# Image 1's residual, statistics, normalisation and pooling placed behind image 0's sampling

**Trace summary.** The page is one execution under the profiler, slowest core; times in us unless marked ns, Lnnn a source line. Parts: engine busy times, 40 slices in busy tenths (PEclk is TensorE's granted clock), DMA queues, the critical chain, the costliest instruction groups (busy, mean ns, idle before and its releaser), DMA issues.

```text
span 222.9 us, 2742 instructions; the slowest of 8 cores (217.1 to 222.9 us)
## 1 busy us (share of the span) xinstructions
PE 198.0 (89%) x1018; PEld 116.5 (52%) x1018; DVE 160.4 (72%) x314; ACT 93.2 (42%) x157; POOL 12.4 (6%) x20
## 2 busy tenths in 40 slices
PE   0789997999799859799999999999998999899792
PEld 0524576557247548734665864468884244244230
DVE  2441574957985999597693971445998899999973
ACT  2036676136062844815037962001011546547410
POOL 8000000000000001001200000000001000000000
PEclk9999999999999975799999999999999999999978
DMA  5994000000000000000000000000000000000004
GB/s 118 282 309 155 0 0 1 0 3 1 0 3 0 0 0 0 3 0 3 0 1 0 3 0 3 3 3 0 0 0 1 0 0 0 3 1 0 6 37 151
DMA packets 3491, 6.09 MB, mean 27 GB/s; under 512 B 848, under 2 KB 1808, under 8 KB 3472
## 3 DMA queue, kind: packets, MB, share of 16 engines
q1 hardware_dynamic: 3472, 5.85, 8.6%
HBM read 4.80 MB, written 1.05 MB: 26 GB/s over the span
## 4 chain that ended last, share of the span: by engine, by line
PE 51%; DVE 26%; issue 7%; ACT 7%; DMA 4%; SPq 2%; POOL 0%; POOLq 0%; DVEq 0%; ACTq 0%
PE psO L632 13%; PE psN L958 6%; PE psO L597 5%; PE psN L597 4%; PE psN L754 4%; DMA pwT<-in_pwT 4%; DVE xc L1589 3%; PE psO L699 3%; DVE GQt L1877 2%; PE psM L609 2%; PE psN L774 2%; PE psN L718 2%; DVE GTs L1902 2%; ACT xn L1134 2%; PE psN L686 2%
## 5 line engine op out<-in xcount | busy, mean ns | idle before, releaser
L632 PE MATMUL psO<-samp,w 128*128 128x512 f32 x72 | 33.2, 600 | 0.0
L754 PE MATMUL psN<-GQt,xq 64*128 64x144 f32 x192 | 18.2, 330 | 3.8 <-DVE GQt L1877 2.2
L632 PEld LDWEIGHTS psO<-samp,w 128*128 128x128 f32 x72 | 12.8, 190 | 13.2 <-issue 12.3
L754 PEld LDWEIGHTS psN<-GQt,xq 64*128 64x128 f32 x192 | 15.2, 216 | 7.0 <-issue 4.5
L1305 ACT ACTIVATE samp<-psN,vec 128x512 f32<-128x512 f32 x20 | 13.6, 687 | 9.3 <-PE psN L958 9.3
L1098 ACT ACTIVATE samp<-psN 128x576 f32<-128x576 f32 x24 | 14.7, 647 | 5.2 <-PE psN L754 4.9
L1134 ACT ACTIVATE xn<-x,gst 128x1024 f32<-128x1024 f32 x4 | 5.0, 1253 | 21.7 <-DVE gst L1471 21.7
L557 POOL TENSOR_TENSOR gst<-gst,neg_half 128x1 f32<-128x1 f32 x8 | 5.3, 660 | 144.4 <-DVE gst L1451 144.4
L800 PE MATMUL psN<-img,w 128*128 128x512 f32 x28 | 13.1, 605 | 0.2 <-DVE img L1732 0.2
L1877 DVE STREAM_TRANSPOSE GQt<-GTs 128x576 f32<-128x576 f32 x16 | 12.2, 768 | 0.1
L1902 DVE TENSOR_TENSOR GTs<-hf 128x576 f32<-128x576 f32 x16 | 11.7, 735 | 0.1
(11 more groups left out here) (209 smaller groups left out, 380.1 us busy)
## 6 DMA issues: line engine op xcount, KB each, us to landing
w<-in_w SPq DMA_DIRECT2D x2, 576.0 KB, 7.8
out<-yout SPq DMA_DIRECT2D x4, 256.0 KB, 2.1
x2p<-in_r SPq DMA_DIRECT2D x1, 576.0 KB, 9.9
xin<-in_x SPq DMA_DIRECT2D x2, 256.0 KB, 3.1
xin<-in_x SPq DMA_DIRECT2D x1, 512.0 KB, 6.5
tab<-in_tab SPq DMA_DIRECT2D x1, 430.0 KB, 6.1
kh_w<-in_kh SPq DMA_DIRECT2D x1, 320.0 KB, 7.8
kv_w<-in_kv SPq DMA_DIRECT2D x1, 320.0 KB, 7.9
```

The source lines that it names most:

```text
L632: last = mm(dst[:, h, :], wgt[:, k, :], rhs(h, k), start=(k == 0), stop=(k == K9 - 1))
L754: last = mm(pair(s, u)[:, g, :].rearrange("p (k r c) -> p k r c", k=K9, c=SW)[:, :, :, cols], xQ[rows, t, a, e, :], w[rows, e, :, :, cols] ...
```

**Old kernel.**

| what | value |
|---|---|
| time, median of 3 runs | 222.92 us |
| profiled execution: its own time | 224.68 us |
| profiled execution: span of the slowest core (core 2) | 222.9 us |
| spans of all cores | 217.1 to 222.9 us |
| mean granted clock of a core | 0.965 to 0.987 |
| PE, DVE, ACT busy | 198.0, 160.4, 93.2 us |
| image 1's first-layer residual, VectorE (L1802) | 1.21 us |
| its two statistics (L1423), between tiles | 0.65 and 0.69 us |
| its normalisation, ScalarE (L1134) | 1.24 us |
| its pooling, VectorE (L424 to L429) | 1.29, 1.29, 1.23, 1.23 us |
| last copies of blocks before image 1's sampling, ScalarE (L1098) | 119.60 to 120.68 us |

**Computes.**

```python
x = x + _L0_conv_ref(_gn(x), ...)   # deformable sampling, depthwise and pointwise conv
x = x + _L1_conv_ref(_gn(x), ...)   # the layer that the change touches
x = x + _L2_conv_ref(_gn(x), ...)   # 3x3 conv with binarised weights
x = x + _L3_conv_ref(_gn(x), ...)   # separable attention

def _gn(v, G=32, eps=1e-05):        # mean and variance over 4 channels and the image
    ...
    return ((g - m) / jnp.sqrt(s + eps)).reshape(v.shape)

def _L1_conv_ref(x, off_w, off_b, mod_w, mod_b, w, b):
    xp = avg_pool3(x)
    offset = conv2d(xp, off_w, off_b, STRIDE, PAD)
    mask = 2.0 * jax.nn.sigmoid(conv2d(xp, mod_w, mod_b, STRIDE, PAD))
    return deform_conv2d(xp, offset, mask, w, b)   # bilinear, 9 taps with own offsets, then 3x3 weights
```

**Modification.** On VectorE the table `between` goes, and the same work stands behind the last tile of image 0, ahead of pooling. ScalarE normalises image 1 behind its last copy of image 0. On TensorE the group mean moves from the sampling into the convolution's first half, image 1's offset products from the first half into the second, and the blocks and the far flag's product later. VectorE keeps the far flag one tile earlier, and ScalarE's copies of blocks stand in one order for both images.

```diff
--- before.py
+++ after.py
@@ -745,8 +745,6 @@
 
                         pe.wait_ge(om2_ready, since(om2_ready, 2))
                         pe.wait_ge(far_ready, since(far_ready, 1))
-                    if s == 0 and u == 7:
-                        group_mean("L1B")
                     w = GQt[(TILES * s + n) % RING]
                     for a in range(SIDES):
                         for g in range(2):
@@ -893,8 +891,13 @@
                         pe.wait_ge(q_smp_sb, since(q_smp_sb, STEPS * (s + 1)))
 
 
+                    def second_offsets():
+                        offsets(3, 3, 27)
+                        blocks(1, (0, 1))
+                        doubles(1)
+
+
                     def second_parts():
-                        lower_half()
 
                         pe.wait_ge(pooled_ready, since(pooled_ready, 2))
                         offset_parts(3, img[1], w1off)
@@ -902,12 +905,12 @@
 
                     pe.wait_ge(q_smp_sb, since(q_smp_sb, STEPS * s + THREE))
                     if s == 0:
-                        hooks = {(0, 4): second_parts, (0, 6): lambda: offsets(3, 3, 27), (0, 7): lambda: doubles(1),
-                                 (1, 1): lambda: blocks(1, (0, 1)),
-                                 (1, 3): lambda: blocks(1, (2, 3)), (1, 5): lambda: blocks(1, (4, 5)),
+                        hooks = {(1, 0): lower_half, (1, 2): second_parts, (1, 4): second_offsets,
+                                 (1, 5): lambda: blocks(1, (2, 3)), (1, 6): lambda: blocks(1, (4, 5)),
                                  (1, 7): lambda: blocks(1, (6, 7))}
                         if not general:
-                            hooks[1, 4] = far
+                            hooks[0, 2] = lambda: group_mean("L1B")
+                            hooks[1, 8] = far
                         conv(psO[0], w1, samples, hooks)
                     else:
                         hooks = {(0, 5): lambda: group_mean("L2A")}
@@ -1230,8 +1233,7 @@
                     if s:
                         parts(3)
                         strips(1)
-                    else:
-                        blocks(0, range(2))
+                    blocks(s, range(2))
 
                     act.wait_ge(om2_ready, since(om2_ready, s + 1))
                     for e in range(PAIRS):
@@ -1239,12 +1241,12 @@
                         ins = nc.scalar.activation(of_pair, om2[:, e, 2].rearrange("p (t g k) -> p g t k", g=2, k=K9),
                                                    ACT.Sigmoid)
                     ins.then_inc(mask_ready, 1)
+                    blocks(s, range(2, 4))
                     if s == 0:
-                        blocks(0, range(2, 4))
 
                         act.wait_ge(conv_ready, since(conv_ready, 2))
                         copy(x[1][:], psT.rearrange("p b c -> p (b c)")).then_inc(conv_copied, 1)
-                    blocks(s, range(0 if s else 4, TILES))
+                    blocks(s, range(4, TILES))
 
                     act.wait_ge(distances_ready, since(distances_ready, s + 1))
                     nc.scalar.activation(hats4[:, 1], hats4[:, 1], ACT.Abs).then_inc(unsigned_ready, 1)
@@ -1287,13 +1289,12 @@
                         for u in range(STEPS):
                             t, e = ORDER[u // PAIRS], u % PAIRS
 
-                            if s == 0 and u == 11:
-                                normalise("L1B")
-
                             act.wait_ge(q_smp, since(q_smp, STEPS * s + u + 1))
                             c0 = SW * (t // 2)
                             copy(taps[:, t % 2, e::PAIRS, :, :, c0:c0 + SW].rearrange("p g k r c -> p g (k r) c"),
                                  pair(s, u).rearrange("p g (e c) -> p g e c", c=SW)).then_inc(q_smp_sb, 1)
+                        if s == 0:
+                            normalise("L1B")
                 normalise("L2A")
 
 
@@ -1883,17 +1884,12 @@
                             own.step(v_.tensor_tensor(x, x, mask_of(s, 1), ALU.mult))
                             own.settle()
 
-                        between = {2: second_added, 3: lambda: half_stats("L1B", 0), 4: lambda: half_stats("L1B", 1),
-                                   5: lambda: end_stats("L1B"), 7: lambda: affine_var("L1B"), 8: lambda: affine_scale("L1B")}
                         hy, hx = ([h.rearrange("p t e k b -> p t (e k) b") for h in t] for t in (hy4, hx8))
                         for n in range(TILES + 1):
+                            if s and n == TILES // 2 - 1:
+                                keep_flag()
                             if n == TILES // 2:
-                                if s:
-                                    keep_flag()
-
                                 odd_hats()
-                            if s == 0 and n in between:
-                                between[n]()
                             if n < TILES:
                                 o = TILES * s + n
                                 if o >= GQS:
@@ -1907,6 +1903,10 @@
                                 transposed(0)
                             elif n > 1:
                                 transposed(n - 1)
+                        if s == 0:
+                            second_added()
+                            stats("L1B")
+                            affine("L1B")
                     if s == 0:
                         for part in range(4):
                             pool_rows(1, part)
```

**After the run.** The kernel now needs 1.0% less time.

The kernel took 220.67 us, median of 11 runs (218.98 to 221.85), against 222.92 us before; the ratio is 0.990 with a 95% interval of 0.986 to 0.993. So it is faster by 2.25 us. In the second comparison it was 220.49 against 222.90 us, ratio 0.989 (0.986 to 0.992).

A forecast was written before the change was run, and what follows sets the result against it. No single engine was taken to bound the kernel around the change. VectorE's earlier last tile of image 1 (minus 3.1 us) and TensorE following sooner (minus 1.6) summed to minus 4.7; forecast 218.5 us, range 216.6 to 221.0.

The forecast's parts named there:

- The clock: Image 0's sampling: tiles every 1.36 us against 1.25 us of TensorE work, so the clock likely holds.
- The forecast's other branch: If the clock still falls in image 0's sampling, that core keeps 2 to 3 us of it; kernel about 221.
- The end of image 0's sampling: Sampling of image 0 ends at 88.2 us instead of 95.1.
- VectorE's last tile at 86.9: VectorE's last tile of image 0 ends near 86.9 us instead of 90.4.
- The series from the moved work to the offset products: After image 0's sampling: statistics to 89.9, scale 92.3, normalisation 93.7, pooling 98.8; offset products still start at 98.6 us.
- Image 1's first tile product: Start of image 1's sampling: stays at 114.2 us.
- blocks and hats end near 117: Before image 1's sampling: eleven convolution steps instead of four done; blocks and hats ready before VectorE wants them.
- VectorE's last tile of image 1: End of image 1's sampling on VectorE: from 129.0 to 125.9 us, minus 3.1.
- The term that failed: End of image 1's sampling: TensorE follows VectorE's last tile by 1.3 us, not 2.9; minus 1.6.
- everything behind is shifted: All that follows image 1's sampling moves earlier by the sum, minus 4.7 us.
- A slower kernel through a clock that falls in both samplings: Image 1's sampling ends at 134 us instead of 131.9; kernel 225; chance of slower 0.04.

The follow-up runs named there:

- second comparison: The unchanged kernel after, run once more beside the shorter pooling series, against the kernel before at 222.90 us; 220.49 us, ratio 0.989 (0.986 to 0.992).

**Why the gain was forecast, and why it is half of what was forecast.**

The main cause of the measured gain: with image 1's work out from between its tiles, image 0's sampling ends earlier and, on most cores, no longer at half clock, so TensorE can start image 0's convolution 5.9 us earlier (19.27 instead of 25.17 us after a common event, VectorE's copy of image 0's doubled offsets, on the slower cores). The new order gives TensorE that convolution to do while image 1 is normalised and pooled. Of the 5.9 us 2.7 are given back, mostly as waits of TensorE, and image 1's convolution starts 3.2 us earlier (58.80 instead of 61.99). Both parts are needed: with image 1's work moved and TensorE's order kept, the kernel was 1.7% slower than before (interval 0.8 to 2.5%); with TensorE's new order, the block order and the earlier flag, and the work left between the tiles, it was 1.2% slower (0.6 to 1.9%).

The 3.2 us in terms, for the cores that started at 25.17; the first term is measured with the work left between the tiles:

| term | us | from |
|---|---|---|
| the clock at 1.00 in image 0's sampling | -1.63 | 61.99 to 60.36, with filler products in TensorE's idle gaps and nothing moved |
| image 0's sampling without image 1's work in it, at full clock | -4.27 | convolution start 23.54 to 19.27 |
| more time between the two convolution starts, mostly waits of TensorE | +2.71 | 39.53 us instead of 36.82, of which idle 2.64 instead of 0.58 |
| sum | -3.19 | 61.99 to 58.80 |

The last two terms show that the change moves the bound. In the kernel before, TensorE took 36.8 us from one convolution start to the next on every core (23.54 to 60.34, 25.17 to 61.99) and was idle for 0.58 of them. After, it takes 39.5 us, and with one of image 1's four pooling additions left out, so that its offset products came 1.13 us earlier, the stage ended 1.13 us earlier.

Point by point:

- The clock. The forecast was that it likely holds, because the tiles come faster. Before, it fell in image 0's sampling on all eight cores; after, on two of eight, and in a second profile on none. Before, TensorE was busy 1.25 of the 4 us from 76 to 80 us on core 2, fell soon after and ran at 0.50, 1.2 GHz; after, on core 0, it was busy 2.36 of the 4 us at the same place behind the common event and stayed at 1.00, 2.4 GHz. That the idle gaps were the cause before is shown by the filler products: with six of them the clock held on all cores. The busy time doesn't tell the cores after apart: cores 5 and 7 were busy 2.36 us there too, and their clock fell, for some 3.4 us. The forecast's other branch, that such a core keeps 2 to 3 us of the half clock, is wrong: image 0's convolution started at 19.28 there as on the others. So once the work is moved, the clock that held isn't what makes the early start. The Trainium skill's page "TensorE: Matmul & The Clock Gate", in "What's actually happening", gives the array's clock these two levels and reports no value between them in three measured kernels, and the trace agrees: windows of 2 us show 0.50 or 1.00, with values between only where the clock changes. Its section "Loop structure matters more than you think" calls VectorE's copies out of PSUM between output tiles harmless and a long DMA wait between matmuls harmful; here no DMA was involved, and two waits for VectorE's tiles, 1.10 and 1.91 us on core 2, came ahead of the fall.
- The end of image 0's sampling. It was put at 88.2 us on the axis of core 2 before, where the common event, VectorE's copy of image 0's doubled offsets, stands at 69.83 us; with the 19.27 us measured behind that copy it is 89.1. VectorE's last tile at 86.9 was right (17.09 us behind it). What was left out is that the last two tiles come back to back, so that TensorE has more than one tile's steps left when the last is ready.
- The series from the moved work to the offset products. On the same axis pooling was to end at 98.8 and the offset products to start where they did, at 98.6; measured 99.2 for both. Image 1's first tile product was to stay at 114.2; measured 114.7. All are 0.4 to 0.6 us late. The statistics were ready when forecast (90.0 against 89.9), but VectorE then waited 1.28 us for the group mean, which TensorE makes only behind two convolution steps, and these began 0.9 us late: the scale came at 92.7 instead of 92.3. As this series now sets the end, a group mean ahead of the second step, about when the statistics are ready, might shorten the stage; it was not run. That blocks and hats end near 117 was right (117.0).
- VectorE's last tile of image 1. Forecast 3.1 us earlier, measured 3.2 (59.81 to 56.62). But the reason given, VectorE's 3.66 us wait for ScalarE's hats, isn't what held the stage: with the hats made ahead of the block copies and nothing else changed, VectorE's last tile came 2.5 us earlier, yet image 1's convolution only 0.86 us, and the kernel's time did not move clear of noise (ratio 0.997, interval 0.994 to 1.000). Most of the wait ran while TensorE was still at its own queue. With the whole change VectorE's 3.2 us do reach TensorE, which had itself started 5.9 us earlier.
- The term that failed: TensorE was to follow VectorE's last tile by 1.3 us instead of 2.9, as ScalarE would have no backlog, a term of minus 1.6. It follows by 2.18 us in both kernels (59.81 to 61.99, 56.62 to 58.80). The 2.9 came from a misread row: the last two transposes stand in one row as x2, and the end of the first was taken for the end of both. And the tail is no backlog of ScalarE. In image 1, too, the last two tiles come back to back, their four steps take 2.5 us of TensorE, and the last two wait 0.35 us for a PSUM bank that ScalarE must empty. The term is 0. Without it the sum is minus 3.1, what the stage measured on the slower cores. The stated 218.5 is 4.4 us under the time before and not the 4.7 of the sum; no reason was given for the difference.
- From 3.2 to 2.25 us. The forecast took the slowest core of one profile for the kernel. Before, three of eight cores had a shorter fall of the clock, so the mean gain of the stage in the profiles is 2.8 us. That everything behind is shifted was right: from the start of image 1's convolution to the end a core takes 90.2 us before and 90.1 after, in the mean of eight. The remaining 0.5 us lies ahead of the common event or in the noise: a core reached that event after 67.7 us in the mean of eight before and 68.5 after, and this mean differs by 1.4 us between the eight profiles taken, though the change touches nothing there. In the runs of the second comparison the mean span of the cores fell by 2.25 us (219.37 to 217.12).
- A slower kernel through a clock that falls in both samplings did not come: from image 1's sampling on, the clock was 1.00 up to 200 us on all cores, before and after.

**What to carry to other kernels.**

A long wait of one engine is worth its length only if the engine that needs the result is idle as well: here 3.66 us of VectorE's wait were worth 0.86. Before counting such a wait, look at what the engine behind it does in that time, here TensorE from one convolution start to the next. Work taken out from between a producer's tiles brings the consumer on sooner, but then runs as a series of its own, and the consumer needs other work of about that length: eleven convolution steps fitted (0.20 us of wait), with only four, as in the old order, it stood 6.3 us. Where cores differ in one event, align them on it and look at all of them; here the slowest core of one profile overstated the gain, 3.2 us against 2.8 in the mean.

**What the runs showed of the hardware.**

In one execution of the kernel before TensorE's clock stood at 0.50 for some 3.4 us on core 0, 6.8 on cores 6 and 7 and 10.2 on the other five. Image 0's convolution started accordingly, at 23.54, 24.3 to 24.4 or 25.17 us after the common event, and six filler products put into the idle gaps made it 23.54 to 23.56 everywhere. With image 1's work moved and TensorE's order kept, the clock fell during a stand of 6.30 us and slowed the work behind it, 7.25 us instead of 4.62 for the same 36 matmuls. Where the clock cost nothing, with the fillers and in the kernel after, image 1's convolution started within 0.06 us on all eight cores, counted from the common event.
